# Moving two shared expert chunks behind the sparse tiles in an attention and mixture-of-experts block

## The chip, the cores and the metric

The kernel runs on one core of a Trainium2 chip. The metric is the device time of one execution in microseconds (us), lower is better. A core has five engines that run side by side and meet at semaphores: TensorE (PE, with its weight loads as PEld), VectorE (DVE), ScalarE (ACT), GpSimd (POOL) and SyncE (SP, which here only issues DMAs). GpSimd issues DMAs too: the scatters, the gathers and the stores of the sparse results.

## The reference

Four batches of 512 rows with 256 features go through cross-attention and then through a feed-forward layer with 64 routed experts, of which each row uses 8, and 2 shared experts that every row uses.

```python
x = x + xattn(layernorm(x), ctx, ctx, Wq, Wk, Wv)
xf = layernorm(x).reshape(-1, 256)
probs = softmax(xf @ router_w + router_b)
tw, ti = top_k(probs, 8); tw = tw / tw.sum(-1, keepdims=True)
routed = sum over e of cw[:, e] * (silu(xf @ w1[e] + b1[e]) @ w2[e] + b2[e])
shared = sum over s of silu(xf @ sw1[s] + sb1[s]) @ sw2[s] + sb2[s]
x = x + routed + shared
```

Here cw[:, e] is a row's weight for expert e, zero for experts that it did not choose. All is in float32. A product is made of three matmuls on operands that are split into a high and a low part (`three`, L333 to L336, and the three matmuls of each `down`).

## The kernel before, in words

The 2048 rows are 16 tiles of 128 rows, four to a batch. The work goes through four stages, and each engine's program is written out in this order.

*Attention* (about 0 to 100 us). For each batch: normalise, project, scores, attend, add to x, normalise again into the rows `xn2` (ACT, `normalise_x2`), transpose them on PE into `xn_hi` and `xn_lo`, compute the router's logits and choose 8 experts. The first 11 tiles (SPARSE) are handled sparsely: GpSimd scatters their normalised rows into DRAM, into a region for each expert (`scatter`, L1448, 88 indirect DMAs of 128 rows, in order). The last 5 tiles (DENSE) are computed for all 64 experts. Batch 3's normalised rows (`xn2_last`) lie on the same bytes as batch 0's, so `normalise_x2(3)` waits for batch 0's scatters (`s_disp[0]`, L873).

*Shared chunks* (to about 219 us). The two shared experts are cut into 8 chunks of 128 hidden features. A chunk of one batch is an item: `up(i)`, 6 matmuls of 512 columns, SiLU and a high part on ACT, a low part on VectorE, `down(i)`, 12 matmuls of 256 columns. 32 items (N_SHARED): first batches 0 and 1 with all 8 chunks, then batches 2 and 3 with all 8 again, whose weights SP loads anew (`load_ffn(g)`, a ring of six chunks, each load waiting for the chunk six before it). PE runs `up` two items ahead of `down`. Among the items SP loads the expert weights w1all and w2b1 for the sparse stage (`load_w1all`, `load_w2all`, 8 halves of 1028 KB for w2b1), and the weights by expert for the dense rows go out to DRAM and later come back, spread over the partitions (`cw_dram`, `load_cwb`).

*Sparse tiles* (to about 342 us). 38 groups of four expert tiles (QUADS): SP loads the rows (`xt`), PE transposes them (`turn`, L784), multiplies up (`expert_up`, L806) and down (`expert_down`, L824), ACT and VectorE copy the result to `y_sb`, GpSimd stores it to DRAM (L1479). The first group can only be loaded when all scatters and the store `cw_dram` have landed (L447 to L449).

*Dense tiles and gathers* (to the end). 32 units, one for each pair of experts: `dense_up(c)`, 12 matmuls of 320 columns, SiLU, multiplication with cwb, split, `dense_down(c)`, 15 matmuls of 256 columns that add up in PSUM. `dense_up(0)` is issued before the last sparse `expert_up`. Meanwhile, when all y stores have landed (L1482), GpSimd gathers for each sparse tile the 8 result rows of every row (L1487, 88 indirect DMAs, a ring of four tiles `g_sb`), and VectorE adds them with their weights to x (`gathered`, L1309): three adds behind each dense unit, from unit 6 on, tile t from unit 6 + 3t on; what is left comes after the loop. SP stores the output.

An engine's program is followed strictly in order, so a wait on SP holds back every later load, and an add that waits for a gather holds back VectorE's part of the dense units.

## Time and profile before

| what | value |
|---|---|
| time before, median of 3 runs | 488.51 us (486.8 to 490.63) |
| the profiled execution: time | 490.24 us |
| its span, first to last instruction | 488.4 us |
| mean granted TensorE clock | 0.967 |
| PE busy | 435.7 us (89%) |
| VectorE busy | 351.9 us (72%) |
| GpSimd busy | 254.2 us (52%) |
| ACT busy | 230.5 us (47%) |

The profile is of one execution. Its span leaves out 1.84 us around the instructions. Times in its views are counted from the start of the span. In the timeline a row is: start, length (of several instructions that were merged, from the first start to the last end), engine, line, operation, output and inputs, count, and in brackets the idle time of the engine just before it and what ended it. A busy PE is not PE at its peak, since matmuls overlap; the chain of waits shows how far apart they start.

### The profile page before, as it was taken

What the parts mean: (1) busy time and instruction counts of PE and PEld (TensorE: products, weight loads), DVE (VectorE), ACT (ScalarE), POOL (GpSimd) and SP (SyncE); (2) the same over time, 40 slices, a digit from 0 to 9 for tenths busy, and PEclk for the clock granted to TensorE, in tenths of its full rate; (3) what the DMA queues carried; (4) which work ended last, traced back from release to release, by engine and by line L of the source; (5) the groups of instructions that cost most, each with busy time, mean ns of one, the idle gap of its engine ahead of it and who ended that gap; (6) DMA issues with size and microseconds to landing.
All of it is one profiled execution on the core that took longest, in us unless ns stands there. A gap on an engine that the chain in (4) does not pass through costs nothing.

```text
span 488.4 us, 9487 instructions
## 1 busy us (share of the span) xinstructions
PE 435.7 (89%) x3256; PEld 375.6 (77%) x3256; DVE 351.9 (72%) x951; ACT 230.5 (47%) x392; POOL 254.2 (52%) x255
## 2 busy tenths in 40 slices
PE   8989989786799999998999999999998989989820
PEld 6767867575788989996777777777998988989720
DVE  5886778374486589338878878786757888797873
ACT  4514330341654646535666666665753544444300
POOL 1544548777788777400111111111177878877772
PEclk9999999899799999999999999999999999999965
DMA  8997851525477999976999976676779888879533
GB/s 294 318 214 187 211 123 66 172 104 198 166 254 223 292 287 256 282 208 186 321 339 325 344 275 256 235 260 242 272 232 247 243 242 233 248 225 245 189 113 118
DMA packets 45743, 112.91 MB, mean 231 GB/s; under 512 B 8160, under 2 KB 17760, under 8 KB 44672
## 3 DMA queue, kind: packets, MB, share of 16 engines
q1 hardware_dynamic: 31776, 69.30, 49.2%
q0 software_dynamic: 13920, 43.01, 26.5%
q8 instruction: 26, 0.43, 0.4%
q14 instruction: 21, 0.17, 0.1%
HBM read 82.88 MB, written 42.24 MB: 256 GB/s over the span
## 4 chain that ended last, share of the span: by engine, by line
PE 42%; POOL 24%; issue 10%; DVE 9%; DMA 6%; SPq 6%; ACT 2%; POOLq 0%; ACTq 0%; DVEq 0%
POOL g_sb L1487 16%; POOL rows_by_expert L1448 6%; PE ps L824 6%; PE ps L806 6%; PE ps L784 5%; PE ps L334 4%; SPq L466 4%; PE ps L335 4%; PE ps L336 4%; PE ps L670 2%; PE ps L669 2%; PE ps L671 2%; DMA results_by_tile<-y_sb 2%; DVE x_sb L1309 2%; DMA g_sb<-results_by_tile,gather_at 2%
## 5 line engine op out<-in xcount | busy, mean ns | idle before, releaser
L1487 POOL DMA_INDIRECT g_sb<-results_by_tile,gather_at x88 | 100.3, 1140 | 36.2 <-issue 25.9
L1448 POOL DMA_INDIRECT rows_by_expert<-xn,scatter_at x88 | 96.7, 1099 | 28.2 <-issue 25.9
L1479 POOL DMA_DIRECT2D results_by_tile<-y_sb x38 | 20.3, 534 | 121.7 <-DVE y_sb L1384 116.9
L1309 DVE SCALAR_TENSOR_TENSOR x_sb<-g_sb,cw_rank,x_sb 128x256 f32<-128x256 f32 x88 | 42.6, 484 | 19.5 <-DMA g_sb<-results_by_tile,gather_at 17.2
L334 PE MATMUL ps<-xd_lo,w_hi_f 128*128 128x320 f32 (+1 forms) x144 | 47.7, 331 | 8.1 <-DVE w_lo_f L1131 8.1
L957 ACT CAST hd_hi<-hd 128x640 fp32r<-128x640 f32 x32 | 23.3, 727 | 56.2 <-DVE hd L1195 56.2
L703 PE MATMUL ps<-w_lo_f,hd_hi 128*128 128x256 f32 x160 | 45.8, 286 | 2.2 <-DVE hd_lo L1199 2.2
L335 PE MATMUL ps<-xd_hi,w_lo_f 128*128 128x320 f32 (+1 forms) x144 | 45.8, 318 | 0.0
L336 PE MATMUL ps<-xd_hi,w_hi_f 128*128 128x320 f32 (+1 forms) x144 | 45.8, 318 | 0.0
L704 PE MATMUL ps<-w_hi_f,hd_hi 128*128 128x256 f32 x160 | 45.7, 285 | 0.0
L705 PE MATMUL ps<-w_hi_f,hd_lo 128*128 128x256 f32 x160 | 45.6, 285 | 0.0
L784 PEld LDWEIGHTS ps<-id_sb,xt 128*128 128x128 f32 x304 | 32.6, 141 | 14.1 <-issue 13.1
L784 PE MATMUL ps<-id_sb,xt 128*128 128x128 f32 x304 | 41.5, 279 | 2.0 <-DVE xT L1366 1.7
L1384 DVE COPY y_sb<-ps 128x512 f32<-128x512 f32 x38 | 26.3, 691 | 21.0 <-PE ps L824 20.3
L939 ACT ACTIVATE h<-ps,b_sb 128x512 f32<-128x512 f32 x32 | 22.0, 689 | 36.4 <-PE ps L336 34.9
L1131 DVE TENSOR_TENSOR w_lo_f<-w_raw_f,w_hi_f 128x512 fp32r<-128x512 f32 x48 | 32.8, 684 | 6.7 <-ACT w_hi_f L897 6.7
L669 PE MATMUL ps<-w_lo_f,h_hi 128*128 128x256 f32 x128 | 36.7, 287 | 0.0
L670 PE MATMUL ps<-w_hi_f,h_hi 128*128 128x256 f32 x128 | 36.5, 285 | 0.0
L671 PE MATMUL ps<-w_hi_f,h_lo 128*128 128x256 f32 x128 | 36.5, 285 | 0.0
L334 PEld LDWEIGHTS ps<-xd_lo,w_hi_f 128*128 128x128 f32 x144 | 27.1, 188 | 11.9 <-DVE w_lo_f L1131 10.3
L1189 DVE TENSOR_TENSOR h_lo<-h,h_hi 128x512 fp32r<-128x512 f32 x32 | 21.9, 685 | 15.9 <-ACT h_hi L944 15.8
L1011 ACT COPY y_sb<-ps 128x512 f32<-128x512 f32 x38 | 22.3, 587 | 23.2 <-PE ps L824 23.2
(221 smaller groups left out, 1175.7 us busy)
## 6 DMA issues: line engine op xcount, KB each, us to landing
xt<-rows_by_expert SPq DMA_DIRECT2D x152, 128.0 KB
results_by_tile<-y_sb POOLq DMA_DIRECT2D x38, 512.0 KB, 4.6
w_raw_f<-in_w_ffn SPq DMA_DIRECT2D x48, 256.0 KB, 4.1
cwb<-cw_by_expert SPq DMA_DIRECT2D x64, 160.0 KB, 4.5
w2b<-in_w2b_rows SPq DMA_DIRECT2D x8, 1028.0 KB
rows_by_expert<-in_x SPq DMA_DIRECT2D x4, 2048.0 KB, 23.1
w1all<-in_w_rows SPq DMA_DIRECT2D x4, 1024.0 KB, 6.1
cT<-in_ctxT SPq DMA_DIRECT2D x4, 512.0 KB, 9.2
```

The lines of the kernel that those rows point to most:

```text
L334: pe.matmul(dst, l_hi, r_lo, start=first, stop=False)
L335: pe.matmul(dst, l_lo, r_hi, start=False, stop=False)
L336: return pe.matmul(dst, l_hi, r_hi, start=False, stop=last)
L669: pe.matmul(dst, h_hi[:, hs, rows], w_lo_f[:, slot, D:2 * D], start=first and t % 2 == 0, stop=False)
L670: pe.matmul(dst, h_hi[:, hs, rows], w_hi_f[:, slot, D:2 * D], start=False, stop=False)
L671: last = pe.matmul(dst, h_lo[:, hs, rows], w_hi_f[:, slot, D:2 * D], start=False, stop=False)
L703: pe.matmul(dst, hd_hi[:, hs, rows], w_lo_f[:, slot, D:2 * D], start=c == 0 and t % 2 == 0, stop=False)
L704: pe.matmul(dst, hd_hi[:, hs, rows], w_hi_f[:, slot, D:2 * D], start=False, stop=False)
L784: last = pe.transpose(ps[0][:, r // 2, (r % 2) * D + c * P:(r % 2) * D + (c + 1) * P], xt[:, k % X_RING, r, c * P:(c + 1) * P], id_sb[:])
L1309: dve.scalar_tensor_tensor(x_sb[:, t, :], g_sb[:, t % G_RING, r * D:(r + 1) * D], cw_rank[:, t, r:r + 1], x_sb[:, t, :], ALU.mult, ALU.add ...
L1448: pool.indirect_dma_start(xs_dram, bass.IndirectOffsetOnAxis(ap=scatter_at[:, t, r:r + 1], axis=0), xn2[:, t, :], None).then_inc(s_disp[t ...
L1487: pool.indirect_dma_start(g_sb[:, t % G_RING, r * D:(r + 1) * D], None, ys_dram, bass.IndirectOffsetOnAxis(ap=gather_at[:, t, r:r + 1].bit ...
```

## The change

Batch 3's rows `xn2_last` get a place of their own (66 KB into the first region, where attention's temporaries lay), so that ACT waits for the end of attention (`s_po`) in place of batch 0's scatters. The third quarter of w2b1 covers that place, so its two loads wait for batch 3's transposes (`s_px2T`).

The last two shared chunks of batches 2 and 3 (LEFT = 2, four items) leave the shared stage, which then has 28 items. They come back as two units ahead of the 32 dense units: `dense_up(u)` for u < 2 takes two blocks of 512 columns (batches 2 and 3), there is no multiplication with cwb, and `dense_down(u)` goes over 8 tiles. The dense units after them use tiles 3 to 7 of the same PSUM banks. The results of tiles 8 and 9 are added to x behind unit 4 (one add), the rest in three adds at the end, where there were two. The batch 2 operands now have to live through the sparse stage, so w2s and some small buffers move; hd's ring holds 1024 columns.

SP waits for all y stores before the first cwb load of the dense stage.

```diff
-    N_SHARED = 2 * 2 * SHARED
+    LEFT = 2
+    N_SHARED = 2 * (2 * SHARED - LEFT)
+    G0 = 2 * SHARED - LEFT
+    UNITS = LEFT + ROUTED
...
-        xn2_last = at("xn2_last", X2, [P, LT, D])
+        xn2_last = at("xn2_last", A0 + 66 * KB, [P, LT, D])
...
+        def blocks_of(u):
+            return (2, BLK) if u < LEFT else (NB, DB)
...
-            for g in range(W_RING, 2 * SHARED):
+            for g in range(W_RING, W_RING + 8):
                 load_ffn(g)
                 piece = g - W_RING
                 if piece < 4:
                     load_w1all(piece)
-                elif piece < 10:
+                else:
                     load_w2all((piece - 4) // 2, piece % 2)
-            sp.wait_ge(s_up, N_SHARED // 2)
+            sp.wait_ge(s_px2T, B)
+            for half in range(2):
+                load_w2all(2, half)
+            sp.wait_ge(s_up, 2 * SHARED)
             for half in range(2):
                 load_w2all(3, half)
...
             sp.wait_ge(s_T, QUADS)
+            if LEFT:
+                for j in range(Y_RING):
+                    sp.wait_ge(s_ys[j], 16 * len(range(j, QUADS, Y_RING)))
             for c in range(C_RING):
                 load_cwb(c)
             sp.wait_ge(s_U, 2 * QUADS)
-            for g in range(2 * SHARED + 4, 2 * SHARED + W_RING):
+            for g in range(G0 + 4, G0 + W_RING):
                 load_ffn(g)
...
-                for n in range(NB):
+                count_n, wide = blocks_of(u)
+                for n in range(count_n):
                     some = slice(n * DB, (n + 1) * DB)
                     for k in range(KT):
                         cols = slice(k * P, (k + 1) * P)
...
+                        r_hi = xn_hi[2 + n][:, k, :] if u < LEFT else xd_hi[:, k, some]
...
-                for t in range(DENSE):
+                lowest = 0 if u < LEFT else HT - DENSE
+                for t in range(lowest, HT):
...
                 if b == SB:
-                    act.wait_ge(s_disp[0], 16 * LT * TOP)
+                    act.wait_ge(s_po, B)
...
-            for c in range(ROUTED):
-                dense_item(c)
+            for u in range(UNITS):
+                dense_item(u)
+                if LEFT and u == LEFT + 2:
+                    dve.wait_ge(s_down, N_SHARED + LEFT)
+                    dve.wait_ge(s_ev, B)
+                    add_units(ps[2], 0, 0, slice(0, 2))
                 for _ in range(3):
-                    if to_add and GATHER_FIRST + to_add[0][0] * GATHER_EACH <= c:
+                    if to_add and GATHER_FIRST + to_add[0][0] * GATHER_EACH <= u:
                         gathered(*to_add.pop(0))
```

The first place is on SP, the loads between the shared items: `w2b_50` is w2b1 (a half-quarter of the expert weights), `w_raw_f` a chunk of the ring, `cwT` the weights by expert, `xt` the rows of the first sparse groups. Before:

```order
L378 DMA w_raw_f<-in_w_ffn 128x512
L427 DMA w2b_50<-in_w2b_rows 64x4112 x3
L378 DMA w_raw_f<-in_w_ffn 128x512 x2
L443 DMA cw_by_expert<-cwT 64x640
L378 DMA w_raw_f<-in_w_ffn 128x512 x2
L455 DMA xt<-rows_by_expert 32x1024 x12
```

And now:

```order
L391 DMA w_raw_f<-in_w_ffn 128x512
L440 DMA w2b_50<-in_w2b_rows 64x4112 x5
L391 DMA w_raw_f<-in_w_ffn 128x512 x2
L459 DMA cw_by_expert<-cwT 64x640
L391 DMA w_raw_f<-in_w_ffn 128x512 x2
L471 DMA xt<-rows_by_expert 32x1024 x12
```

The chunk ahead of the train is chunk 15 before and chunk 13 now; five loads of expert weights stand in one train where there were three.

The second place is on SP too, where the dense stage's loads begin, with the semaphores that each row waits for (`s_T` the last sparse transposes, `s_ys` the y stores, `s_U` the last sparse up, `s_dhcw` VectorE's multiplication with cwb). Before:

```order
L472 DMA cwb<-cw_by_expert 64x640 [waits s_T]
L472 DMA cwb<-cw_by_expert 64x640 x7
L378 DMA w_raw_f<-in_w_ffn 128x512 [waits s_down,s_U]
L378 DMA w_raw_f<-in_w_ffn 128x512 [waits s_down]
L472 DMA cwb<-cw_by_expert 64x640 [waits s_dhcw]
```

And now:

```order
L488 DMA cwb<-cw_by_expert 64x640 [waits s_ys1,s_ys2,s_ys0,s_T]
L488 DMA cwb<-cw_by_expert 64x640 x7
L391 DMA w_raw_f<-in_w_ffn 128x512 [waits s_down,s_U]
L391 DMA w_raw_f<-in_w_ffn 128x512 [waits s_down] x3
L488 DMA cwb<-cw_by_expert 64x640 [waits s_dhcw]
```

The eight cwb loads now stand behind the y stores, and every chunk from that of unit 4 on stands behind them.

The third place is on PE, at the last sparse groups, where the first dense unit stands between an `expert_down` (from w2b1) and the last `expert_up` (from w1all). Before:

```order
L824 MATMUL ps<-w2b_50,hT 128x256 x3
L334 MATMUL ps<-xd_lo,w_hi_f 128x320 [waits s_tevD,s_tevA,s_wlo_f]
L335 MATMUL ps<-xd_hi,w_lo_f 128x320
L336 MATMUL ps<-xd_hi,w_hi_f 128x320
L334 MATMUL ps<-xd_lo,w_hi_f 128x320
```

And now:

```order
L851 MATMUL ps<-w2b_50,hT 128x256 x3
L341 MATMUL ps<-xn_lo_56,w_hi_f 128x512 [waits s_tevD,s_tevA,s_wlo_f]
L342 MATMUL ps<-xn_hi_53,w_lo_f 128x512
L343 MATMUL ps<-xn_hi_53,w_hi_f 128x512
L341 MATMUL ps<-xn_lo_56,w_hi_f 128x512
```

These are the first rows of twelve in either case: 320 columns of the dense rows before, 512 columns of batch 2 and then of batch 3 now.

## Rows read from the trace of the kernel before

**Rows 1.** The page, chain of waits by engine and line, share of the span.

```profile
POOL g_sb L1487 16%; POOL rows_by_expert L1448 6%; PE ps L824 6%; PE ps L806 6%; PE ps L784 5%; PE ps L334 4%; SPq L466 4%; PE ps L335 4%; PE ps L336 4%; PE ps L670 2%; PE ps L669 2%; PE ps L671 2%; DMA results_by_tile<-y_sb 2%; DVE x_sb L1309 2%; DMA g_sb<-results_by_tile,gather_at 2%
```

**Rows 2.** Busy time in a stretch: length, PE, PEld, DVE, ACT, POOL, clock, DMA, GB/s.

```profile
130.00:201.00 71.00, 70.05 (x490) 62.81 (x488) 52.01 (x124) 40.14 (x62) 56.37 (x49) 1.00 0.93 265
```

**Rows 3.** Timeline around batch 3's normalisation: POOL, ACT and PE.

```profile
116.80 0.20 POOL L1421 TENSOR_TENSOR shift<-neg_mean,rstd 128x4 f32<-128x4 f32 x1
...
121.87 2.07 ACT L876 ACTIVATE xn_last<-x_sb,shift,rstd 128x256 f32<-128x256 f32 x4 [10.54 <-DMA rows_by_expert<-xn,scatter_at]
...
124.66 0.77 PE L334 MATMUL ps<-xn_lo,w_hi_f 128*128 128x512 f32 x1 [7.43 <-ACT h L939]
```

**Rows 4.** Busy time in two short stretches behind it, columns as in rows 2.

```profile
122.00:124.00 2.00, 0.00 (x0) 0.00 (x0) 0.00 (x0) 2.00 (x5) 1.40 (x2) 0.55 0.28 98
...
128.00:130.00 2.00, 2.00 (x15) 2.00 (x15) 0.23 (x1) 0.00 (x0) 1.53 (x2) 0.75 0.35 125
```

**Rows 5.** Timeline at the first sparse group: POOL, SP and PE.

```profile
200.39 1.11 POOL L1448 DMA_INDIRECT rows_by_expert<-xn,scatter_at  x1 [0.30 <-issue]
...
210.96 5.74 SPq L455 DMA_DIRECT2D xt<-rows_by_expert  x12
...
218.85 1.03 PE L784 MATMUL ps<-id_sb,xt 128*128 128x128 f32 x8
```

**Rows 6.** The line of the scatters (L1448), from start to landing.

```profile
DMA to landing us min/median/max: 2.4/2.4/5.5
```

**Rows 7.** DMA issues: count, KB each, median us from issue to landing.

```profile
w_raw_f<-in_w_ffn SPq DMA_DIRECT2D x48, 256.0 KB, 4.1
...
cw_by_expert<-cwT SPq DMA_DIRECT2D x1, 160.0 KB, 13.1
```

**Rows 8.** Waits of SP: us in total, times, longest.

```profile
SPq L448 <- DMA rows_by_expert<-xn,scatter_at: 1.7, 1, 1.7
...
SPq L449 <- DMA cw_by_expert<-cwT: 0.2, 1, 0.2
```

**Rows 9.** Timeline of POOL between the last result store and the first gather.

```profile
342.96 0.53 POOL L1479 DMA_DIRECT2D results_by_tile<-y_sb  x1 [0.33 <-issue]
353.13 1.19 POOL L1487 DMA_INDIRECT g_sb<-results_by_tile,gather_at  x1 [9.64 <-DMA results_by_tile<-y_sb]
```

**Rows 10.** Groups of POOL from 353 to 466, then from 466.9: busy us, mean ns.

```profile
L1487 POOL DMA_INDIRECT g_sb<-results_by_tile,gather_at x77 | 89.4, 1161 | 32.8 <-issue 22.6 <-DMA results_by_tile<-y_sb 9.6 <-DVE x_sb L1309 0.6
...
L1487 POOL DMA_INDIRECT g_sb<-results_by_tile,gather_at x11 | 10.9, 988 | 3.4 <-issue 3.4
```

**Rows 11.** Timeline of VectorE in the dense stage: a split, and adds of gathers.

```profile
363.27 0.83 DVE L1199 TENSOR_TENSOR hd_lo<-hd,hd_hi 128x640 fp32r<-128x640 f32 x1 [0.19 <-ACT hd_hi L957]
368.28 1.53 DVE L1309 SCALAR_TENSOR_TENSOR x_sb<-g_sb,cw_rank,x_sb 128x256 f32<-128x256 f32 x3 [4.19 <-DMA g_sb<-results_by_tile,gather_at]
...
403.67 1.60 DVE L1309 SCALAR_TENSOR_TENSOR x_sb<-g_sb,cw_rank,x_sb 128x256 f32<-128x256 f32 x3 [1.03 <-DMA g_sb<-results_by_tile,gather_at]
...
414.60 1.52 DVE L1309 SCALAR_TENSOR_TENSOR x_sb<-g_sb,cw_rank,x_sb 128x256 f32<-128x256 f32 x3
...
482.18 4.13 DVE L1309 SCALAR_TENSOR_TENSOR x_sb<-g_sb,cw_rank,x_sb 128x256 f32<-128x256 f32 x8 [6.49 <-DMA g_sb<-results_by_tile,gather_at]
```

**Rows 12.** Waits of all engines, columns as in rows 8.

```profile
DVE x_sb L1309 <- DMA g_sb<-results_by_tile,gather_at: 17.2, 6, 6.5
```

**Rows 13.** Chain of waits: matmuls of 256, 512 and 320 columns, start and share.

```profile
204.94 0.12 PE ps L671
...
208.60 0.23 PE ps L334
...
337.42 0.14 PE ps L334
```

**Rows 14.** The line of the result stores (L1479), from issue to landing.

```profile
DMA to landing us min/median/max: 2.9/4.6/9.4
```

**Rows 15.** Timeline of SP at the end of the sparse stage.

```profile
334.72 6.08 SPq L472 DMA_DIRECT2D cwb<-cw_by_expert  x8
```

More of the change, by code:

```diff
@@ L139, in build @@
         w_hi_f = at("w_hi_f", W0 + 12 * KB, [P, W_RING, 2 * D], F32R)
-        w1s = at("w1s", W0 + 4 * KB, [P, 2, QUAD, P])
-        hT = at("hT", W0 + 16 * KB, [P, 2, 2, P])
-        w2s = at("w2s", XN + 16 * KB, [P, 6, D + 1])
+        FREE = (G0 + 4) % W_RING
+        assert FREE % 2 == 0
+        w1s = at("w1s", W0 + FREE * 2 * KB, [P, 2, QUAD, P])
+        hT = at("hT", W0 + 12 * KB + FREE * 2 * KB, [P, 2, 2, P])
         H0 = W0 + 24 * KB
@@ L162, in build @@
         xT = at("xT", C0, [P, 2, REST, KT, P])
[L163 to L165 removed]
+        hd = at("hd", A0, [P, H_RING, HALF])
+        hd_lo = at("hd_lo", A0, [P, H_RING, HALF], F32R)
+        hd_hi = at("hd_hi", A0 + H_RING * HALF * 4, [P, H_RING, HALF], F32R)
         g_sb = at("g_sb", A0 + 32 * KB, [P, G_RING, TOP * D])
[L167 removed]
+        assert 2 * H_RING * HALF * 4 <= 32 * KB and 32 * KB + G_RING * TOP * D * 4 <= XN
         at_now = C0 + 8 * KB
@@ L186, in build @@
         rows_c = small("rows_c", [P, 4 * E + 2 * OVER])
+        rb_sb = small("rb_sb", [P, E])
+        rw = small("rw", [P, KT, 2, E], F32R)
+        chosen = small("chosen", [P, BT, E], BF16)
+        so_far = small("so_far", [P, SB, E], BF16)
+        first_rows = small("first_rows", [P, SPARSE, TOP])
+        scatter_at = small("scatter_at", [P, SPARSE, TOP], U32)
+        w2s = at("w2s", EARLY, [P, 6, D + 1])
+        assert at_now - EARLY >= 6 * (D + 1) * 4
+        id_sb = small("id_sb", [P, P])
         row_first = rows_c[:, 0:E]
@@ L496, in _ @@
                 sp.wait_ge(s_acc, TOP * (t + 1))
+                if LEFT and t >= HT:
+                    sp.wait_ge(s_ev, B + 1 if t < HT + 2 else B + 2)
                 sp.dma_start(out[:, some], x_sb[:, some]).then_inc(s_store, 16)
@@ L687, in dense_up, with dense_down @@
                         cols = slice(k * P, (k + 1) * P)
-                        last = three(pe, ps[c % 2][:, n, 0:DB], w_hi_f[:, slot, cols], w_lo_f[:, slot, cols],
-                                     xd_hi[:, k, some], xd_lo[:, k, some], k == 0, k == KT - 1)
+                        r_hi = xn_hi[2 + n][:, k, :] if u < LEFT else xd_hi[:, k, some]
+                        r_lo = xn_lo[2 + n][:, k, :] if u < LEFT else xd_lo[:, k, some]
+                        last = three(pe, ps[u % 2][:, n, 0:wide], w_hi_f[:, slot, cols], w_lo_f[:, slot, cols],
+                                     r_hi, r_lo, k == 0, k == KT - 1)
                 last.then_inc(s_up, 1)
-            def dense_down(c):
-                slot = (2 * SHARED + c) % W_RING
-                hs = c % H_RING
-                pe.wait_ge(s_hlo, N_SHARED + c + 1)
-                if c == 0:
+            def dense_down(u):
+                slot = (G0 + u) % W_RING
+                hs = u % H_RING
+                pe.wait_ge(s_hlo, N_SHARED + u + 1)
+                if u == 0:
                     pe.wait_ge(s_yA, QUADS)
                     pe.wait_ge(s_yB, QUADS)
-                for t in range(DENSE):
+                lowest = 0 if u < LEFT else HT - DENSE
+                for t in range(lowest, HT):
                     dst = ps[2 + t // 4][:, t % 4 // 2, (t % 2) * D:(t % 2 + 1) * D]
-                    rows = slice(t * P, (t + 1) * P)
-                    whole = c == ROUTED - 1 and (t % 2 == 1 or t == DENSE - 1)
-                    pe.matmul(dst, hd_hi[:, hs, rows], w_lo_f[:, slot, D:2 * D], start=c == 0 and t % 2 == 0, stop=False)
+                    rows = slice((t - lowest) * P, (t - lowest + 1) * P)
+                    begins = u == 0 and (t % 2 == 0 or t == lowest)
+                    whole = u == UNITS - 1 and t % 2 == 1 or u == LEFT - 1 and t % 2 == 1 and t < HT - DENSE
+                    pe.matmul(dst, hd_hi[:, hs, rows], w_lo_f[:, slot, D:2 * D], start=begins, stop=False)
                     pe.matmul(dst, hd_hi[:, hs, rows], w_hi_f[:, slot, D:2 * D], start=False, stop=False)
@@ L838, in _ @@
             dense_up(1)
-            for c in range(ROUTED):
-                if c + 2 < ROUTED:
-                    dense_up(c + 2)
-                dense_down(c)
+            for u in range(UNITS):
+                if u + 2 < UNITS:
+                    dense_up(u + 2)
+                dense_down(u)
         @block.scalar
@@ L1012, in _ @@
                              ps[2 + k % 2][:, 0, :].rearrange("p (t d) -> p t d", d=D)).then_inc(s_yA, 1)
-            for c in range(ROUTED):
-                dense_item(c)
+            for u in range(UNITS):
+                dense_item(u)
         @block.vector
```

128 lines of the change are left out of this document (66 added, 62 removed).

## The prediction

> **What bounds the kernel now.** I read the chain of waits first, then the stages, then the seams between them in the timeline. The chain [rows 1] has two large pieces on GpSimd: 16% in the gathers (L1487) and 6% in the scatters (L1448). While the shared chunks run, PE is full, 70.05 of 71 us [rows 2]. So different stages have different limits, and each part of the change has to be priced in its own.
>
> In the shared stage PE is the limit, with one hole before it. ACT waited 10.54 us before batch 3's rows (L876) for scatters of batch 0, and PE stood still for 7.43 us behind it [rows 3]; after that the granted clock was 0.55 at 122 us and 0.75 at 128 us, the 1.2 GHz level in part of each slice [rows 4]. The other thing ACT needs there, POOL's shift, was done at 117.0 [rows 3].
>
> PE transposed the first sparse tile at 218.85, coming straight from shared work. But the data was not much earlier: the last scatter was issued at 200.39, and SP issued the first tile load at 210.96 [rows 5]. A scatter lands 2.4 us after its start at the median and 5.5 at most, where the view has a landing [rows 6]. The store of the weights by expert, issued behind a train of expert weights, took 13.1 us [rows 7], and SP's wait for it ended 0.2 us after its wait for the scatters [rows 8].
>
> At the end the gathers set the time. The last result store was issued at 342.96, and the first gather came at 353.13 after 9.64 us of waiting for it [rows 9]. From there 77 gathers cost 1161 ns each while the dense stage ran, and the last 11 cost 988 [rows 10]. The last tile's gather let VectorE go on at 482.18, 129.0 us after the first gather's start; eight adds (4.13 us) and the last output store (2.1) close the span of 488.4 [rows 11]. VectorE waited for gathers six times, 17.2 us in all, the longest 6.5 [rows 12]. That longest is the one at 482.18 [rows 11], so 10.7 us of waits lie inside the dense loop: the gathers held the dense stage back and not the reverse.
>
> **The change part by part**, against the profiled execution (span 488.4, time 490.24). The median of the runs is 488.51, 1.7 below it; I forecast the change and take it off the median.
>
> 1. Batch 3's rows in their own place. ACT's wait ends at 117.1 (POOL's shift) in place of 121.87, 4.8 us earlier. PE then idles some 2.6 us, and the half clock that followed should go: from 124.66 to 129 some 4.3 us of matmul ran at half speed, 2.2 us lost. Bounds 4.8 and 7.0; taken 7.0.
>
> 2. Four shared items leave the shared stage (32 become 28). An item is 6 matmuls of 512 columns at 0.23 us and 12 of 256 at 0.12 [rows 13], 2.82 us; four are 11.3. With part 1 the shared stage would end at 218.85 - 11.3 - 7.0 = 200.6.
>
> 3. But the sparse stage cannot begin there: the last scatter is issued at 200.39, and nothing that POOL's scatters wait for is touched. It lands between 202.8 (2.4 us) and 205.9 (5.5 us); I take 204.5. Four loads at 5.74/12 = 0.48 us [rows 5] take 1.9, and a load's landing lies between 2.4 (a scatter's median) and 4.6 (a result store's median [rows 14]); taken 2.9. The first transpose comes at 209.3 (207.1 to 212.4): 9.55 us earlier, not 18. Of parts 1 and 2 some 8.7 us turn into PE waiting for scatters.
>
> 4. That wait is longer than the 7.43 us of before, so the clock falls again, and the first tiles run at half clock for some 4 us: 0 to 2.2 us, taken 1.2, since SP's loads pace these tiles too.
>
> 5. The first dense unit runs inside the last sparse tiles: 12 matmuls of 512 columns at 0.23 in place of 320 at 0.145 [rows 13], +1.0. The last result store is then issued at 342.96 - 9.55 + 1.2 + 1.0 = 335.6.
>
> 6. Dense loads wait for the result stores. Before, eight weight loads, 6.08 us of issue, began 8 us ahead of the last store [rows 15] and moved beside it. Without them I take the median landing, 4.6 us [rows 14], plus 0.2 for the second of two stores and 0.8 to the first gather: 5.6 us after the last store, not 10.17. That is -4.6 (bounds 0, as before, and -6.3, the smallest landing of 2.9).
>
> What is queued behind this new wait on SP: eight cwb loads, then the chunks of units 4 and 5, then every later load. The two wide units need neither. They and units 2 and 3 cover PE for 12.0 us from the end of the sparse tiles, 1.2 us ahead of the last store: 12 x 0.23 up, two times 24 x 0.12 down, two times 12 x 0.145 up. So PE has work until 10.8 us after the last store. Unit 4's chunk is issued at 4.8 + 6.1 + 0.5 = 11.4, lands 4.1 later (the median of such loads [rows 7]), and is split by ACT and VectorE in 1.3 (an estimate: twice the 0.83 us of such an operation on 640 columns [rows 11], for 512): PE waits from 10.8 to 16.8, a new hole of 6 us.
>
> 7. Is that hole on the path? Before, VectorE was ready for tile 0's adds at 364.1 and waited until 368.28 [rows 11]. Now they are ready 12 us after unit 4's start (three units up, two down, and four operations of about 0.8 us on the way to hd_lo), at 28.8 after the last store; tile 0's gather lands at 5.6 + 15.15 = 20.8. VectorE is 8 us behind, but it takes a tile in 10.9 us (403.67 to 414.60 [rows 11]), while POOL needs 129/11 = 11.7. After nine tiles unit 33's adds stand at 127.2; with PE's last part (1.5), three block adds (2.0) and the adds of tile 9 (4.1) VectorE comes free at 134.8. POOL delivers the last tile at 5.6 + 129.0 + 1.5 = 136.1, where 1.5 is the price of the fast gathers lost: 8 of the 11 at 0.17, since the dense loop now runs nearly to the end. So POOL still sets the end, by 1.3 us: the hole is covered, the 1.5 is paid, and the last 6.2 us stay.
>
> On the 1.5: the rows show gathers of 1161 ns beside the dense loop and 988 after it, not why. By the Trainium skill (GPSIMD Engine Reference, its table of specifications) GpSimd shares its SBUF interfaces with VectorE, with contention when VectorE reads two SBUF inputs, as the dense loop's operations do. By that rule the loss stays; were DMA load the cause, it could be 0.
>
> Moved buffers (w2s, cwT, w1s, hT, hd's ring) keep the same instructions. The third quarter of the expert weights waits for batch 3's transposes, which stand behind the fourth item while that load stands behind the sixteenth. Both cost nothing.
>
> Sum: -9.55 + 1.2 + 1.0 - 4.6 + 1.5 = -10.45 us. Span 478.0 and time 479.8 for the profiled execution; 488.5 - 10.45 = **478** for the median.
>
> **The rivals.**
>
> A. The stores land as late as before, because they and not the loads fill the queues. Gathers gain nothing and SP's loads come 4.6 us later: POOL delivers at 140.7 after the last store, VectorE is free at 139.4. End 335.6 + 140.7 + 6.2 = 482.5, -5.9, time 482.6; with 2.2 us of half clock after the longer hole VectorE decides: 141.6, 483.4, time 483.5. For it: two stores of 512 KB stand back to back in any case. Against it: a median of 4.6 with tile loads beside them.
>
> B. Everything lands fast: scatter and loads 2.4, store 2.9, no fall of the clock. The last store comes at 332.3, POOL delivers 134.4 later, end 472.9, time 473.
>
> C. Slower. SP now issues five loads of expert weights (1028 KB each) in one train where there were three, in a stage whose DMA engines are already busy 0.93 of the time [rows 2]. If scatters and the store by expert still land at 210.8, just ahead of SP's 210.96, the first transpose is at 215.6 (-3.2), the clock costs 2.2 there and 2.2 in the hole, the wide units lie behind it, and the stores land late: last store 343.0, VectorE free at 141.6, end 490.8, time 490.9. It decides from a landing later than about 209. Against it: the train starts behind the sixteenth item and not the twentieth, so the same bytes have longer to drain. The Trainium skill speaks for it (DMA: Bandwidth & Descriptors, Queues, rings and completion order): a semaphore's increment lands only after every earlier write of that DMA engine, across its queues, so scatters would not be seen before weights written ahead of them. The trace agrees so far: SP's waits for the scatters and for the store ended 0.2 us apart [rows 8].
>
> D. The parts do what they say and are hidden: scatters seen at 207 or later, half clock at full price, late stores. 484 to 489.
>
> **How the numbers follow.** Forecast (474.5 to 481.5) 0.55; A 0.20; B 0.10; D 0.09; C 0.06. About 1% (4.9 us, 483.6) is what a measurement of this kernel can tell from no change. Faster: 0.55 + 0.10 + 0.14 of A = 0.79; the same 0.06 of A + 0.08 of D + 0.02 of C = 0.16; slower 0.05. The range goes from 471.5, just under B, to 487, which takes in A and most of D and leaves C out.
>
> **What would show it.** Right: ACT's wait at the normalisation of batch 3 under 1 us; PE idle 6 to 11 us just before the first sparse transpose, which comes near 209; the last result store near 335.6 and the first gather within 6.5 us of it; a hole of about 6 us on PE at unit 4; VectorE's waits for gathers inside the dense loop under 3 us in all. Wrong: a first transpose after 213 (the scatters or the train decide), a last store that lands in 9 us all the same, or a last add that waits for VectorE or PE and not for the gather.

## The result and the profile after

The changed kernel takes 484.29 us (median of 15 runs, 482.10 to 489.26), the kernel before 490.38 (15 runs, 486.80 to 498.22). The ratio is 0.9887, with a 95% interval of 0.9861 to 0.9913: 1.1% or some 5.5 us faster, where I had forecast 10.45. The two profiled executions took 485.86 and 490.24, with spans of 484.1 and 488.4, so the traces have 4.3 us between them.

I read the seams of the trace in the order in which the prediction goes through them. The first is batch 3's normalisation; the rows are of the timeline of POOL, ACT and PE and answer to [rows 3].

```profile
118.71 0.20 POOL L1465 TENSOR_TENSOR shift<-neg_mean,rstd 128x4 f32<-128x4 f32 x1
...
118.94 2.07 ACT L903 ACTIVATE xn_last<-x_sb,shift,rstd 128x256 f32<-128x256 f32 x4 [6.31 <-POOL shift L1465]
...
121.73 0.47 PE L341 MATMUL ps<-xn_lo,w_hi_f 128*128 128x512 f32 x1 [3.21 <-ACT h L966]
```

ACT's wait is now released by the shift, as forecast, but it still lasts 6.31 us, because POOL computes the shift between its scatters (step 1 itself left 5.7 of the 10.54 us; the sign "under 1 us" did not follow from it). The normalisation begins 2.93 us earlier than before and PE's hole shrinks from 7.43 to 3.21 us.

The second seam is the start of the sparse tiles: the timeline of SP, ACT, PE and POOL, answering to [rows 5].

```profile
166.81 3.71 SPq L440 DMA_DIRECT2D w2b<-in_w2b_rows  x5
173.03 8.49 SPq L391 DMA_DIRECT2D w_raw_f<-in_w_ffn  x2
...
201.51 0.62 ACT L924 CAST w_hi_f<-w_raw_f 128x512 fp32r<-128x512 f32 x1 [6.90 <-DMA w_raw_f<-in_w_ffn]
...
203.51 0.58 PE L691 MATMUL ps<-w_lo_f,h_hi 128*128 128x256 f32 x1 [5.38 <-DVE h_lo L1222]
...
203.15 1.14 POOL L1492 DMA_INDIRECT rows_by_expert<-xn,scatter_at  x1 [0.30 <-issue]
...
209.12 5.75 SPq L471 DMA_DIRECT2D xt<-rows_by_expert  x12
...
213.30 1.09 PE L811 MATMUL ps<-id_sb,xt 128*128 128x128 f32 x8 [2.48 <-DMA xt<-rows_by_expert]
```

Two things stand here that I had not forecast. The chunk of weights of the first moved unit came late: SP issued it at 173.03, behind the train of five loads, and ACT could take it only at 201.51, 28 us later. ACT had waited 6.90 us for it, and PE 5.38 behind ACT. (PE was through with the shared work at 210.8 all the same, and then waited 2.48 us for the first tile, so this hole did not set the first transpose.) And the first tile load left SP only 5.97 us after the last scatter. SP stood in its wait for the scatters all that time; these are SP's own waits, in total, times, longest, as in [rows 8]:

```profile
SPq L464 <- DMA rows_by_expert<-xn,scatter_at: 16.1, 1, 16.1
```

What the DMA engines did meanwhile is in the busy time by stretches (length, PE, PEld, DVE, ACT, POOL, clock, DMA share, GB/s, as in [rows 2]).

```profile
153.00:194.00 41.00, 40.87 (x291) 36.78 (x288) 29.88 (x76) 21.95 (x36) 31.85 (x31) 1.00 1.02 262
194.00:198.00 4.00, 4.00 (x29) 3.67 (x28) 0.00 (x0) 0.61 (x1) 2.88 (x3) 1.00 0.98 298
198.00:202.00 4.00, 0.13 (x2) 0.00 (x0) 0.00 (x0) 0.49 (x1) 2.99 (x4) 0.99 1.01 390
202.00:206.00 4.00, 2.49 (x11) 2.49 (x12) 1.99 (x3) 2.37 (x5) 1.98 (x2) 0.50 0.92 354
206.00:209.00 3.00, 3.00 (x17) 3.00 (x16) 0.76 (x1) 0.00 (x0) 0.00 (x0) 0.55 0.20 74
```

The mean busy share of the 16 engines stays at 0.92 to 1.02 from 153 to 206 and then drains (0.20 from 206 to 209). When that is over, the scatters are seen. The clock column shows the price of PE's hole: after it the granted clock is 0.50 and 0.55 up to 209, the 1.2 GHz level for all or most of these stretches.

The third seam, POOL's last result store and the first gather, answers to [rows 9].

```profile
339.79 0.53 POOL L1523 DMA_DIRECT2D results_by_tile<-y_sb  x1 [0.33 <-issue]
344.06 1.02 POOL L1531 DMA_INDIRECT g_sb<-results_by_tile,gather_at  x1 [3.74 <-issue]
```

The gathers begin 4.27 us after the last store in place of 10.17. What became of that gain stands in the group of all gathers (busy us, mean ns, as in [rows 10]) and in the timeline of PE and VectorE, as in [rows 11].

```profile
L1531 POOL DMA_INDIRECT g_sb<-results_by_tile,gather_at x88 | 104.6, 1189 | 30.3 <-issue 29.6 <-DVE x_sb L1344 0.6
...
355.70 0.64 PE L341 MATMUL ps<-xd_lo,w_hi_f 128*128 128x320 f32 x1 [4.72 <-DVE w_lo_f L1164]
...
369.50 1.52 DVE L1344 SCALAR_TENSOR_TENSOR x_sb<-g_sb,cw_rank,x_sb 128x256 f32<-128x256 f32 x3
...
469.95 1.89 DVE L1430 TENSOR_TENSOR x_sb<-ps,x_sb 128x512 f32<-128x512 f32 x3 [0.71 <-PE ps L732]
...
477.79 4.13 DVE L1344 SCALAR_TENSOR_TENSOR x_sb<-g_sb,cw_rank,x_sb 128x256 f32<-128x256 f32 x8 [3.44 <-DMA g_sb<-results_by_tile,gather_at]
```

The same 88 gathers cost 1189 ns each, against 1140 over the whole of the train before (89.4 + 10.9 us over 88 gathers [rows 10]). From the first gather's start to the last eight adds it is 133.73 us, before 129.05.

The sum of the seams, after less before: first transpose -5.55 (213.30 against 218.85), from there to the last store +2.38, from the store to the first gather -5.90, from there to the last adds +4.68, the tail +0.1: -4.3, all that the spans have between them.

### The profile page after: what moved, and what is told of

Same layout as the page of the kernel before. It is cut to its first block and busy times, and to the rows that moved or that the text cites. A ratio compares the mean times of both kernels' runs of the same rounds, so it can differ in the third digit from the quotient of the medians.

```text
span 484.1 us, 9485 instructions
## 1 busy us (share of the span) xinstructions
PE 437.7 (90%) x3256; PEld 379.0 (78%) x3256; DVE 352.4 (73%) x951; ACT 231.0 (48%) x388; POOL 259.9 (54%) x255
## 5 line engine op out<-in xcount | busy, mean ns | idle before, releaser
L1531 POOL DMA_INDIRECT g_sb<-results_by_tile,gather_at x88 | 104.6, 1189 | 30.3 <-issue 29.6
L730 PE MATMUL ps<-w_lo_f,hd_hi 128*128 128x256 f32 x176 | 49.9, 284 | 1.6 <-DVE hd_lo L1233 1.6
L731 PE MATMUL ps<-w_hi_f,hd_hi 128*128 128x256 f32 x176 | 49.8, 283 | 0.0
L732 PE MATMUL ps<-w_hi_f,hd_lo 128*128 128x256 f32 x176 | 49.8, 283 | 0.0
L990 ACT CAST hd_hi<-hd 128x640 fp32r<-128x640 f32 (+1 forms) x34 | 25.4, 747 | 38.5 <-DVE hd L1229 38.5
L924 ACT CAST w_hi_f<-w_raw_f 128x512 fp32r<-128x512 f32 x48 | 29.2, 609 | 16.4 <-DMA w_raw_f<-in_w_ffn 16.4
L730 PEld LDWEIGHTS ps<-w_lo_f,hd_hi 128*128 128x128 f32 x176 | 33.7, 191 | 2.0 <-DVE hd_lo L1233 2.0
L1233 DVE TENSOR_TENSOR hd_lo<-hd,hd_hi 128x640 fp32r<-128x640 f32 (+1 forms) x34 | 28.9, 849 | 7.7 <-ACT hd_hi L990 7.7
L732 PEld LDWEIGHTS ps<-w_hi_f,hd_lo 128*128 128x128 f32 x176 | 33.8, 192 | 0.0
L731 PEld LDWEIGHTS ps<-w_hi_f,hd_hi 128*128 128x128 f32 x176 | 33.6, 191 | 0.0
```

What stands on the lines that cost most here:

```text
L730: pe.matmul(dst, hd_hi[:, hs, rows], w_lo_f[:, slot, D:2 * D], start=begins, stop=False)
L731: pe.matmul(dst, hd_hi[:, hs, rows], w_hi_f[:, slot, D:2 * D], start=False, stop=False)
L732: last = pe.matmul(dst, hd_lo[:, hs, rows], w_hi_f[:, slot, D:2 * D], start=False, stop=whole)
L990: act.copy(hd_hi[:, hs, 0:wide], hd[:, hs, 0:wide]).then_inc(s_hhi, 1)
L1233: dve.tensor_tensor(hd_lo[:, hs, 0:wide], hd[:, hs, 0:wide], f32(hd_hi[:, hs, 0:wide]), ALU.subtract).then_inc(s_hlo, 1)
L1531: pool.indirect_dma_start(g_sb[:, t % G_RING, r * D:(r + 1) * D], None, ys_dram, bass.IndirectOffsetOnAxis(ap=gather_at[:, t, r:r + 1].bit ...
```

## The experiments

Two questions were open: why the sparse tiles begin 4 us later than I reckoned, and why 5.9 us won at the gathers' start came to 1.2 at their end. In the first expectations, theory D is that the first sparse tile waits for the DMA engines to work off the bytes of the shared stage. All edits are made to the changed kernel, and all ratios are to the kernel before on the same chip.

**1. The expert weights early.** From here on "last scatter" is its issue on POOL.

```diff
-            for g in range(W_RING, W_RING + 8):
+            load_w1all(0)
+            load_w1all(1)
+            for g in range(W_RING, G0 + 2):
                 load_ffn(g)
                 piece = g - W_RING
...
+                if piece == 0:
+                    load_w1all(2)
+                    load_w1all(3)
+                elif piece < 4:
+                    if piece == 3:
+                        sp.wait_ge(s_px2T, B)
+                    for half in range(2):
+                        load_w2all(piece - 1, half)
...
```

> The changed kernel, but the twelve 1 MB expert-weight loads are issued two per chunk load from the start of the shared stage, so none stands as a train ahead of the chunk of unit 0. Theory D (the first sparse tile waits until the DMA engines have worked off the bytes of this stage): DMA is busy from about 117, the first xt load moves from 209.1 to about 206.7 (last scatter's issue 204.3 plus 2.4 for landing), ScalarE's 6.9 us wait for the raw weights goes under 1 us, time about 481.5. Rival P (the last scatter is seen about 5 us after its issue whatever else is queued): first xt load stays at 208.5 to 209.5 and the time at 484, though the 6.9 us wait goes too.

Busy time by stretches of this kernel, then POOL's last scatter, SP's first tile load and PE's first transpose:

```profile
153.00:194.00 41.00, 40.86 (x295) 36.78 (x290) 29.90 (x76) 21.88 (x35) 31.85 (x31) 1.00 0.80 245
194.00:198.00 4.00, 4.00 (x30) 3.74 (x29) 1.29 (x2) 2.71 (x5) 3.08 (x4) 1.00 0.44 153
198.00:202.00 4.00, 4.00 (x36) 4.00 (x35) 1.85 (x2) 0.83 (x2) 3.08 (x4) 1.00 0.30 102
...
206.00:209.00 3.00, 0.00 (x0) 0.00 (x0) 0.00 (x0) 0.00 (x0) 0.00 (x0) 0.50 0.51 138
...
203.96 0.96 POOL L1494 DMA_INDIRECT rows_by_expert<-xn,scatter_at  x1 [0.30 <-issue]
...
206.51 5.45 SPq L473 DMA_DIRECT2D xt<-rows_by_expert  x12
...
210.90 1.97 PE L813 MATMUL ps<-id_sb,xt 128*128 128x128 f32 x8 [7.77 <-DMA xt<-rows_by_expert]
```

The DMA share falls from 1.01 to 0.30 just ahead of the seam, the scatter is seen 2.55 us after its issue, the first tile load goes at 206.51, and both PE's hole and ACT's wait for the raw weights are gone. So the lateness of scatters and chunk was the bytes queued on the DMA engines: D is right on the mechanism, P wrong. On the time it was too hopeful (about 481.5). 484.14 us, ratio 0.9889 (0.9817 to 0.9960), no gain that can be told from the changed kernel: as soon as the bytes are out of the way, POOL's last scatter sets the start, and it stands within a few us of them. The 2.4 us won at the first transpose were also nearly gone at the last result store (339.11 against 339.79): PE had now waited 7.77 us, and the granted clock was 0.50 from 206 to 218, the 1.2 GHz level under the first tiles.

**2. The chunks of units 4 and 5 ahead of the wait for the stores.**

```diff
+            sp.wait_ge(s_U, 2 * QUADS)
+            for g in range(G0 + 4, G0 + W_RING):
+                load_ffn(g)
             if LEFT:
                 for j in range(Y_RING):
                     sp.wait_ge(s_ys[j], 16 * len(range(j, QUADS, Y_RING)))
             for c in range(C_RING):
                 load_cwb(c)
-            sp.wait_ge(s_U, 2 * QUADS)
-            for g in range(G0 + 4, G0 + W_RING):
-                load_ffn(g)
```

> The changed kernel, but the two chunk loads of units 4 and 5 are issued ahead of the wait for the y stores and of the eight cwb loads. Theory G (the end is set by 88 gathers at 1.48 us each from the last result store on): TensorE's hole of about 6 us before unit 4 shrinks under 2 us, the gathers issued in that stretch slow from 0.95 to 1.2 us or more, and the time stays within 1.5 us of 484.3. Rival H (the hole lies on the path): the time falls by the hole, to about 479.

The hole before unit 4 is gone; PE has no wait at all from 338 to 362. The four gathers that start from 348.29 to 353.15 take 1.18 to 1.45 us, where in the changed kernel those from 349.38 to 353.13, most of them in the hole, take 0.95, as theory G expected. VectorE's end in the timeline:

```profile
466.87 1.89 DVE L1430 TENSOR_TENSOR x_sb<-ps,x_sb 128x512 f32<-128x512 f32 x3 [0.70 <-PE ps L732]
...
476.40 4.13 DVE L1344 SCALAR_TENSOR_TENSOR x_sb<-g_sb,cw_rank,x_sb 128x256 f32<-128x256 f32 x8 [5.12 <-DMA g_sb<-results_by_tile,gather_at]
```

The block adds stand 127.96 us after the last store (338.91) in place of 130.16, and VectorE then waits 5.12 us for the gather in place of 3.44. 483.74 us, ratio 0.9856 (0.9772 to 0.9941): the hole lies beside the gathers, as theory G and step 7 of the prediction have it. The interval is wide, and a small gain is not excluded.

**3. Part 1 undone.**

```diff
                 act.wait_ge(s_sh[1], b + 1)
                 if b == SB:
+                    act.wait_ge(s_disp[0], 16 * LT * TOP)
                     act.wait_ge(s_po, B)
```

> The changed kernel, but batch 3's normalisation waits for batch 0's scatters again, as before the change. Theory D: the loads of expert weights, which are paced by the shared items, start about 3 to 5 us later, the first xt load and the end move by as much: 487 to 489. Rival P (scatters' issue alone sets the start of the sparse tiles): first xt load at 209 to 209.5, time 484 to 485.

```profile
200.80 0.96 POOL L1493 DMA_INDIRECT rows_by_expert<-xn,scatter_at  x1 [0.30 <-issue]
...
210.30 5.75 SPq L471 DMA_DIRECT2D xt<-rows_by_expert  x12
```

487.97 us, ratio 0.9952 (0.9912 to 0.9992), as D says and not P. The shared items run later, so the loads that they pace run later (the first one behind batch 3's rows leaves SP at 130.05 and not at 124.82), and the last scatter, issued 2.35 us sooner than in the changed kernel, is seen only 9.5 us after its issue.

**4. No wait for the stores.** The three lines of the new wait taken out.

> The changed kernel without the new wait of the cwb and chunk loads for the y stores. Theory W (the loads hold up the y stores, and the gathers wait for these): first gather 8 us or more after the last result store is issued instead of 4.3, time 487 to 488. Rival N (the hole that the wait opens before unit 4 costs what the wait gives): the hole goes, the gathers start later, time 484 to 485.

```profile
339.65 0.53 POOL L1520 DMA_DIRECT2D results_by_tile<-y_sb  x1 [0.33 <-issue]
345.83 1.02 POOL L1528 DMA_INDIRECT g_sb<-results_by_tile,gather_at  x1 [5.64 <-DMA results_by_tile<-y_sb]
```

485.48 us, ratio 0.9900 (0.9860 to 0.9941): N, half a us above its range. The hole is gone. The wait starts the gathers 1.9 us earlier (4.27 against 6.18 after the last store) and opens the hole; the span behind the last store is 143.95 us without it, 144.3 with it. So the wait is worth nothing that can be measured here, and most of the 5.9 us at this seam did not come from it. Why the first gather came 10.17 us after the last store before and 6.18 here is not settled; in experiment 5, which has neither the wait nor the moved chunks, it is 7.50.

**5 and 6. No chunk moved, and four.** `LEFT = 0` and `LEFT = 4` in place of 2.

> The changed kernel with no chunk moved behind the sparse tiles (all 32 shared items ahead of them, as before; the wait for the y stores goes with it), batch 3's rows still in their own place. Theory D (the first sparse tile waits for the DMA engines and for GpSimd's scatters, not for the shared items): TensorE's shared stage ends 11 us later but still near the first xt load, the first transposed tile moves by at most 2 us, the last result store by at most 2 us, time 483.5 to 486.5. Rival M (the moved chunks buy the earlier start, as I reckoned): first transposed tile 5 us or more later, time 488 to 491.

> The changed kernel with four chunks moved instead of two. Theory D: the first sparse tile stays where the scatters let it start, within 2 us of 213.3; TensorE idles some 11 us more before it; the two more wide units make the dense stage longer by 8 to 11 us of TensorE's time, of which the gathers' own end hides some 8: time 484 to 489. Rival M: the sparse tiles start 5 us or more earlier and the time falls to 480 or less.

With none moved: 488.54 us, ratio 0.9949 (0.9905 to 0.9992). The first tile load leaves SP at 208.55, but PE is at shared work until 218.26, so the start is the shared stage's, not the scatters'. My theory D was wrong there; M is right (first transpose 4.96 us later than in the changed kernel). What part 1 had won was lost in the same stage again to a chunk that came late: PE waited 2.69 us for its weights at 200, and the granted clock was 0.66 from 200 to 205.

With four moved: 488.42 us, ratio 0.9973 (0.9926 to 1.0019). The timeline of PE, then of VectorE:

```profile
209.56 1.97 PE L811 MATMUL ps<-id_sb,xt 128*128 128x128 f32 x8 [18.45 <-DMA xt<-rows_by_expert]
...
478.45 1.89 DVE L1430 TENSOR_TENSOR x_sb<-ps,x_sb 128x512 f32<-128x512 f32 x3 [1.23 <-PE ps L732]
480.25 4.12 DVE L1344 SCALAR_TENSOR_TENSOR x_sb<-g_sb,cw_rank,x_sb 128x256 f32<-128x256 f32 x8
```

PE waits 18.45 us ahead of the sparse tiles, and at the end the last adds wait for no gather any more: TensorE's last unit has become the bound. The time is in theory D's range, but its first tile is not: it came 3.7 us sooner than in the changed kernel, with the last scatter issued at 202.17 and seen 3.20 us later. Two chunks are about what the wait for the scatters can take.

**7. Most of VectorE's dense-stage work left out.** From unit 2 on both splits and the multiplication by the routing weights run on 8 columns, and TensorE uses the high parts three times. This kernel leaves the low parts and most of the weighting out of its result.

```diff
-                    dve.tensor_tensor(hd[:, hs, 0:wide], hd[:, hs, 0:wide], cwb[:, c % C_RING, :], ALU.mult).then_inc(s_dhcw, 1)
+                    dve.tensor_tensor(hd[:, hs, 0:8], hd[:, hs, 0:8], cwb[:, c % C_RING, 0:8], ALU.mult).then_inc(s_dhcw, 1)
...
```

> The changed kernel with most of VectorE's dense-stage work left out: from unit 2 on the multiplication by the routing weights and both splits run on 8 columns instead of 512 to 640, and TensorE multiplies the high parts three times instead (same instructions, another result). The adds of the gathered rows stay. Theory V (the gathers are stretched by what VectorE does beside them): their mean falls from 1189 ns under 1010, from the first gather's start to the last one's end 131 us become 115 or less, and the time falls to 472 to 478, set by TensorE's last unit. Rival R (the gathers keep their own pace): mean over 1150, time 483 or more.

```profile
L1533 POOL DMA_INDIRECT g_sb<-results_by_tile,gather_at x88 | 85.3, 969 | 30.3 <-issue 29.0 <-DVE x_sb L1346 1.2
...
466.29 1.89 DVE L1432 TENSOR_TENSOR x_sb<-ps,x_sb 128x512 f32<-128x512 f32 x3 [1.80 <-PE ps L732]
468.09 6.60 DVE L1346 SCALAR_TENSOR_TENSOR x_sb<-g_sb,cw_rank,x_sb 128x256 f32<-128x256 f32 x13
```

478.63 us in one run, just outside theory V's 472 to 478. The gathers cost 969 ns and their train takes 111.8 us (342.14 to 453.93). The DMA loads of the dense stage are all still there, and from 380 to 440 the DMA share is higher than in the changed kernel (1.04 against 0.94), while VectorE is busy 49% of the time and not 93%; so it is not the DMA load. Theory V: what VectorE does beside them stretches the gathers, by 0.22 us each. Then TensorE's last unit sets the end.

**8. Three edits joined.** Those of 1 and 2, and the scale and shift of batch 3 five scatters sooner (`n == 25`).

> Expert weights early, the chunks of units 4 and 5 ahead of the store wait, and batch 3's scale and shift computed five scatters sooner on GpSimd. Theory D (once the loads are early, GpSimd's last scatter sets the sparse start, and the gathers set the end): ScalarE's wait for the shift falls from 6.3 us to about 1, TensorE's shared stage ends some 10 us before the first transpose, the first xt load follows the last scatter by 2.5 to 3 us, time 481 to 484. Rival M (the shared stage lies on the path): every us won there is seen at the end, 476 to 479.

485.13 us, ratio 0.9890 (0.9850 to 0.9930): nothing to be told from the changed kernel. ACT's wait for the shift fell to 2.26 us and the first tile load left SP 2.54 us after the last scatter, but that scatter was no sooner. POOL's timeline shows why:

```profile
112.97 1.41 POOL L1465 TENSOR_TENSOR rstd<-veps,minus_half 128x4 f32<-128x4 f32 x1 [3.84 <-DVE veps L1065]
```

Sooner, POOL itself waits 3.84 us for VectorE's variance, and all scatters behind it with it; the last one is issued at 205.25.

**9 to 11. The additions set apart, and the changed kernel again.** In 9 and 11 edits 1 and 2 with the shift left at `n == 30`, and VectorE's additions of the shared bias at other items; 10 is the changed kernel as it is.

```diff
                 if i == 4:
+                    add_sb2(1)
                     x2_lo(B - 1, ps[1])
                 if i == 6:
+                    add_sb2(3)
                     choose(B - 1, ps[1][:, 0])
...
-                if i in (3, 5, 6, 8):
-                    add_sb2((3, 5, 6, 8).index(i))
+                if i in (3, 5):
+                    add_sb2(0 if i == 3 else 2)
```

The reason is a scatter that takes 5.16 us in the kernel before and in the changed one where most take 0.96. In the changed kernel it stands beside a row of VectorE operations on two SBUF inputs that has no gap, two of 1.21 us among them (POOL, then VectorE):

```profile
138.08 5.16 POOL L1492 DMA_INDIRECT rows_by_expert<-xn,scatter_at  x1 [0.30 <-issue]
...
138.25 1.21 DVE L1360 TENSOR_TENSOR lg<-lg,top 128x1024 f32<-128x1024 f32 x1
139.38 0.68 DVE L1164 TENSOR_TENSOR w_lo_f<-w_raw_f,w_hi_f 128x512 fp32r<-128x512 f32 x1
139.99 0.68 DVE L1222 TENSOR_TENSOR h_lo<-h,h_hi 128x512 fp32r<-128x512 f32 x1
140.59 1.21 DVE L1241 TENSOR_TENSOR x_sb<-x_sb,sb_raw 128x1024 f32<-128x1024 f32 x1
141.73 0.68 DVE L1222 TENSOR_TENSOR h_lo<-h,h_hi 128x512 fp32r<-128x512 f32 x1
```

The scatter ends at 143.24, 0.83 us behind the end of the row at 142.41; its counterpart before ends 0.84 us behind the end of the same row.

> Expert weights early and the chunks of units 4 and 5 ahead of the store wait, and VectorE's four additions of the shared bias (1.22 us each) at items 3, 4, 5 and 6 of the shared stage, two of them in front of waits of VectorE, instead of at 3, 5, 6 and 8. Theory V (a scatter on GpSimd is stretched while VectorE runs 1.2 us additions of two SBUF operands back to back; with the loads early the last scatter sets the sparse start): the scatter of 5.16 us shrinks to 4 or less, the last scatter is issued at 202.5 or sooner after a shift that ends at 119, the first xt load 2.5 to 3 us behind it, time 481 to 483. Rival O (the 5.16 us scatter has another cause, or the stretch only moves to another scatter): sum over the scatters unchanged, last scatter at 203 to 205, time 483.5 to 485.

> The changed kernel again, unedited, beside the next one: 484 within 1.5 us, ratio to the kernel before 0.986 to 0.992.

> The kernel of e9 again. Theory V (the early loads, the closed hole and the shorter scatters together bring some 2 us): 481 to 482.5, ratio 0.981 to 0.986. Rival J (e9's lead was the spread between runs, since GpSimd's first scatter starts up to 3.5 us apart from run to run): ratio 0.986 to 0.991, as the changed kernel.

Experiment 9 gave 481.69 us, ratio 0.9840 (0.9781 to 0.9900), in theory V's range, with the last scatter at 204.46, in rival O's. To tell it from the spread I ran it again beside the changed kernel on one chip: 479.20 us, ratio 0.9738 (0.9693 to 0.9783), below both expectations, against 485.52 us, ratio 0.9870 (0.9822 to 0.9917), as expected. It beats both kernels, the changed one by 6.3 us in that comparison; but the two rounds of the same kernel hardly agree, so the size of its lead is not settled. Between the two profiled executions 2.4 us lie ahead of the first transpose (208.62 against 211.05), none between it and the last store, and 3.2 behind the first gather. POOL and SP in the second of the two:

```profile
132.69 2.03 POOL L1496 DMA_INDIRECT rows_by_expert<-xn,scatter_at  x1 [0.30 <-issue]
...
139.28 3.43 POOL L1496 DMA_INDIRECT rows_by_expert<-xn,scatter_at  x1 [0.30 <-issue]
...
201.79 0.96 POOL L1496 DMA_INDIRECT rows_by_expert<-xn,scatter_at  x1 [0.30 <-issue]
...
204.34 5.45 SPq L473 DMA_DIRECT2D xt<-rows_by_expert  x12
```

The 5.16 us scatter is gone; the one of 3.43 again ends 0.84 us behind the end of the same row, now shorter (141.87). What the scatters behind the shift that take over 1.5 us have above 0.96 sums to 5.3 us here, 6.6 in experiment 9, 9.2 in the changed kernel, 7.5 before and 6.7 in experiment 3. So the first part of the change had itself stretched the scatters by some 2 us: VectorE works where it used to wait. From the shift to the last scatter the gain is smaller: 82.65 us here and 83.97 in experiment 9 against 84.44 and 85.17 in the two traces of the changed kernel.

The second trace of the changed kernel, that of experiment 10, also shows how far the start of the sparse tiles moves from execution to execution (POOL, SP, PE):

```profile
203.91 0.96 POOL L1492 DMA_INDIRECT rows_by_expert<-xn,scatter_at  x1 [0.30 <-issue]
...
206.67 5.75 SPq L471 DMA_DIRECT2D xt<-rows_by_expert  x12
...
211.05 1.09 PE L811 MATMUL ps<-id_sb,xt 128*128 128x128 f32 x8 [4.11 <-DMA xt<-rows_by_expert]
```

Here the queued bytes ran out sooner (DMA share 0.00 from 206.0 on, in the first trace from 208.5 on), and the last scatter is seen 2.76 us after its issue, not 5.97. In both traces SP's first tile load leaves 0.6 to 0.7 us after the share has come to zero.

**12. The additions set apart, alone.** As in 9, with the loads of the changed kernel.

> The changed kernel with nothing but the four shared-bias additions set apart, as in e9 and e11; loads as in the changed kernel. Theory B (two bounds stand close together at the sparse start, the scatters' issue and the bytes queued for the DMA engines, and both must go): the 5.16 us scatter is gone and the last one is issued some 2 us sooner, but the first xt load follows it by 4 us or more, time 483 to 485, ratio 0.984 to 0.990. Rival S (the scatters' issue alone sets the start): first xt load 2.5 to 3 us after the last scatter, time 480 to 482, ratio 0.974 to 0.981 as e11.

```profile
202.56 0.96 POOL L1494 DMA_INDIRECT rows_by_expert<-xn,scatter_at  x1 [0.30 <-issue]
...
209.79 5.75 SPq L471 DMA_DIRECT2D xt<-rows_by_expert  x12
```

In its trace, that of the longest of its six runs (487.53 us), no scatter takes more than 3.42 us, but the last one is seen only 7.23 us after its issue, with the DMA share at 0.96 or more from 194 to 206: that is theory B, and not S's 2.5 to 3 us. The time is 483.03 us, ratio 0.9838 (0.9791 to 0.9885). Its interval reaches into both expectations, so how much of the 6.3 us is due to the additions and how much to the loads is not settled; alone neither the loads (0.9889) nor the additions reached what all three edits did in the second round, but the additions alone reached what these did in the first (0.9840).

## Why the prediction was wrong on the amount

**Steps 1 and 2** had the right mechanism, and the first was too large. The normalisation came 2.9 us earlier and not 4.8; 1.9 us of that is POOL, whose shift came at 118.71 and not at 116.80. The clock after PE's hole did stay up (1.00 from 118 to 135). Experiments 3 and 5 show that each part counts: without the one the ratio is 0.9952, without the other 0.9949, with both 0.9887, so either alone keeps less than half of the gain (their intervals just reach that of the changed kernel). The new hole of 5.38 us at the first moved unit I had not priced: I counted the train of five loads only against the scatters, in rival C, and not against the chunk queued behind it on SP.

**Step 3 is the step that failed.** The last scatter landing at 204.5 ("I take 204.5") put the first transpose at 209.3; it came at 213.30, past the 213 that the prediction had named as a sign of being wrong, and 4.0 of the 6.15 us that the span lacks. Two terms were too small and one too large. The last scatter was issued at 203.15 and not at 200.39, +2.76. Of this 1.91 stood already at the shift, ahead of anything that the moved rows touch; kernels that are the same up to there have the shift anywhere from 117.25 (experiment 7) to 121.09 (experiment 4), so this part is, as far as the traces show, the spread between executions. The other 0.85 came behind the shift: nothing that the scatters wait for was touched, but what stretches them was. And the last scatter was seen not 4.1 but 5.97 us after its issue, +1.86, because the DMA engines still had bytes to work off. The issue of four loads and their landing, 4.8 us by my figures, took 4.18, -0.62.

The rows showed the late landing: SP's wait of 1.7 us for the scatters [rows 8] ended at 210.7, so before too the last scatter had been seen some 10 us after its issue. I read that wait by its length, as small, and took the landing from the median of the line [rows 6]. That median holds for an earlier stretch: for the 37 scatters from 150 to 205 the view before has no landing, and in the changed kernel it gives 13.8 us as the median of the 41 there.

How the two terms share the error changes from execution to execution. In the repeat of the changed kernel (experiment 10) the last scatter came at 203.91 and was seen 2.76 us later, inside my bounds, so the late issue alone was left and the first transpose came at 211.05. The last result store was hardly sooner for it (339.34 against 339.79, forecast 335.6).

By the rule of the Trainium skill that I weighed in rival C (DMA: Bandwidth & Descriptors, Queues, rings and completion order) a semaphore's increment waits for every earlier write of its DMA engine. The runs agree: 2.55 us with the DMA share at 0.30 (experiment 1), 9.5 in experiment 3, where the share is 1.01 until 208. I should have given that rule more than rival C's 0.06.

**Steps 4 and 5** held in their sum, in part by luck: from the first transpose to the last store +2.38 us against +2.2. The clock fell twice, first at the late chunk, up to 209, and again under the first tiles as step 4 has it (0.88 from 214 to 216, 0.50 to 218, 0.76 to 220). But the sum is not fixed: in experiments 1 and 10, where the tiles start earlier, the same stretch is 4.1 and 4.2 us longer than before.

**Step 6** was right in what it said of the hole (4.72 us on PE, PE going again 15.9 us after the last store, forecast 6 and 16.8) and 1.3 us too cautious on the gathers' start. It was largely wrong on the cause: without the wait the start is only 1.9 us later.

**Step 7** was right that the hole is covered (experiment 2) and that POOL sets the end, and mis-sized the price: +4.68 us and not +1.5. I let only 8 of the 11 gathers behind the dense loop become slow ones (8 times 0.17 is 1.4, not 1.5). But gathers under 1.0 us fell from 26 to 16 over the whole train, and the rest were slower too. Experiment 7 shows the cause, VectorE's work beside them: with most of it gone, a gather costs 969 ns. This agrees with what I cited from the Trainium skill (GPSIMD Engine Reference, 1. Specifications), GpSimd sharing its SBUF interfaces with VectorE; that it acts through these interfaces no run here shows by itself.

**The rivals.** D ("scatters seen at 207 or later") came closest; of its three parts the stores were not late. C's late scatters happened too, by less (first transpose 213.30 against its 215.6), and its late stores did not. A and B did not come about.

## What to carry to other kernels

A wait that lasts 1.7 us can still say that what it waits for came late: set the wait's end against the issue of the awaited transfer before you call the landing short. Where the DMA engines are full (a share near 1.0 here), take a transfer's landing from the time that the queued bytes need, and not from a median over the whole run: the last scatter's was 2.55 us at a share of 0.30 and 9.5 at 1.01. Large loads pulled forward and small needed ones kept out from behind them removed that wait here (experiment 1), though that alone won no time that could be measured. Where GpSimd builds indirect transfers all the way through a stage, look at the VectorE operations on two SBUF inputs beside them, rows without a gap above all: here they cost 4.2 us on one scatter, and VectorE's dense work 0.22 us on each gather.

## What the runs showed of the hardware that I had not expected

One scatter of 128 rows took 5.16 us on POOL beside a row of VectorE operations on two SBUF inputs without a gap, and ended 0.83 us behind that row; most scatters took 0.96. With the additions at other items none was above 3.43. Starting the gathers 5.9 us earlier gave 1.2 us at the last adds. And one late chunk cost PE 5.38 us of standing still, and then left it at the 1.2 GHz level (granted clock 0.50 to 0.55) up to 209.
